# V of self-attention: 32x32 block transposes on VectorE and transfers within SBUF in place of transposes on TensorE, with reordered queues

## What was changed

Step `sp_v` on TensorE (two transposes with the identity into a PSUM bank) and on ScalarE (the copy of that bank to `a_v`) are gone. A new step on VectorE, `sp_vt`, transposes the v rows of `a_k` in blocks of 32x32 into one new buffer `a_vt`, and SyncE moves the blocks to their partitions of `a_v` by 8 transfers within SBUF for each batch. `so_pv` waits for these transfers. The orders on all engines are different from before.

```diff
-    ("sp", "v"): ("act", ("v",)),
...
+        a_vt = sb("a_vt", [P, T])
...
+        ld_v = [sem(f"ld_v{n}") for n in range(2)]
...
@@ sync
+            @element
+            def sp_v(i):
+
+                sp.wait_ge(*sp_.after("dve", "vt", i))
+                for c in range(KC):
+                    sp.wait_ge(*so.after("pe", f"pv{c}", i - 2))
+                for b in range(Q4):
+                    for g in range(2):
+                        sp.dma_start(a_v[i % 2][b * L:(b + 1) * L, :, g * L:(g + 1) * L],
+                                     a_vt[(2 + g) * L:(3 + g) * L, :].rearrange("p (t b l) -> p b t l", t=TT, b=Q4)[:, b]).then_inc(ld_v[i % 2], 16)
...
             sp.dma_start(fb2_s[:, :, :], fb2.to_broadcast([P, TT * D]).rearrange("p (t d) -> p t d", t=TT)).then_inc(ld_fb, 16)
+            sp_v(0)
+            sp_v(1)
+            sp_v(2)
+            sp_v(3)
+            sp_v(4)
+            sp_v(5)
             f2_store(0, 0)
             f2_store(0, 1)
+            sp_v(6)
             f2_store(1, 1)
             f2_store(1, 0)
+            sp_v(7)
...
@@ scalar
             def sp_k(i):
                 act.wait_ge(*sa.after("pe", "suA", i - 2))
                 act.wait_ge(*sa.after("pe", "suB", i - 2))
-                act.wait_ge(*sp_.after("pe", "v", i - 2))
+                act.wait_ge(*sp_.after("dve", "vt", i - 2))
...
-            @element
-            def sp_v(i):
-                for c in range(KC):
-                    act.wait_ge(*so.after("pe", f"pv{c}", i - 2))
-                copied(sp_, "sp", "v", i, flat(a_v[i % 2]), TT * 2 * L)
...
@@ vector
+            @element
+            def sp_vt(i):
+
+                dve.wait_ge(*sp_.after("act", "k", i))
+                if i >= 1:
+                    dve.wait_ge(ld_v[(i - 1) % 2], 16 * 2 * Q4 * ((i - 1) // 2 + 1))
+                nc.vector.transpose(a_vt[2 * L:P, :], a_k[i % 2][2 * L:P, :]).then_inc(sp_.sem["dve"], 1)
...
@@ tensor
-            @element
-            def sp_v(i):
-                free("sp", "v", i)
-                pe.wait_ge(*sp_.after("act", "k", i))
-                dst, vT = bank("sp", "v", i), a_k[i % 2]
-                for t in range(TT):
-                    last = nc.tensor.transpose(dst[:, t * 2 * L:(t + 1) * 2 * L], vT[2 * L:P, t * P:(t + 1) * P], ident[2 * L:P, 2 * L:P])
-                last.then_inc(sp_.sem["pe"], 1)
...
             def so_pv(i, c):
                 free("so", f"pv{c}", i)
-                pe.wait_ge(*sp_.after("act", "v", i))
+                pe.wait_ge(ld_v[i % 2], 16 * 2 * Q4 * (i // 2 + 1))
```

More of the change, by code:

```diff
@@ L796, in _ @@
+            f2_rms(1, 0)
             f2_quant(1, 0)
+            xp_b2(3)
             f2_scale(1, 0)
-            f1_scale(2, 1)
+            xp_b2(4)
             xp_rstd(5)
             xp_norm(5)
+            f1_scale(2, 1)
             f1_quant(3, 0)
+            xp_b2(5)
             f1_quant(3, 1)
+            f1_b2(3)
             xs_split(5, 0)
+            xs_split(5, 1)
+            f1_scale(3, 1)
+            f1_b2(2)
+            f2_rms(2, 0)
             f2_rms(2, 1)
-            xs_split(5, 1)
+            f2_quant(2, 0)
@@ L823, in _ @@
             f2_rms(3, 1)
+            f1_scale(4, 0)
+            f2_quant(3, 1)
+            f1_scale(4, 1)
             xp_rstd(7)
-            f2_quant(3, 1)
             xp_norm(7)
             f2_rms(3, 0)
-            f1_scale(4, 1)
             f2_quant(3, 0)
             f1_quant(5, 1)
-            f1_scale(4, 0)
+            f1_quant(5, 0)
+            f2_scale(3, 0)
+            xs_split(7, 0)
+            xp_b2(6)
+            f2_rms(4, 1)
+            f1_scale(5, 0)
             f1_b2(4)
-            f1_quant(5, 0)
@@ L1112, in _ @@
+            sa_exp(2, "A", 0)
             sp_q(3)
-            sa_exp(2, "A", 0)
+            sa_copy(2, "A", 1)
+            sa_copy(2, "B", 3)
+            sa_copy(2, "B", 2)
+            xs_mT(0, 0)
             sa_copy(2, "B", 0)
-            sa_copy(2, "B", 1)
-            sa_copy(2, "B", 2)
-            sa_copy(2, "A", 1)
-            sp_v(2)
-            xs_mT(0, 0)
+            xs_mT(0, 1)
             sa_copy(2, "A", 0)
-            xs_mT(0, 1)
-            sa_copy(2, "B", 3)
+            xs_exp(0, 0, 0)
@@ L1137, in _ @@
             sp_k(4)
+            sa_exp(3, "A", 0)
+            sa_exp(3, "A", 3)
             xm_relu(0, 0)
+            xm_relu(0, 1)
+            xs_mT(1, 0)
+            sa_exp(3, "A", 2)
+            sa_exp(3, "B", 2)
             sa_exp(3, "B", 3)
@@ L1184, in _ @@
+            xs_exp(2, 0, 0)
+            f1_qT(0, 0)
+            xs_mT(2, 1)
+            xs_exp(2, 0, 1)
+            xs_exp(2, 0, 3)
+            xs_exp(2, 0, 2)
+            xm_relu(1, 1)
+            sa_exp(4, "A", 0)
+            xs_exp(2, 1, 0)
+            xs_exp(2, 1, 2)
+            xs_exp(2, 1, 3)
+            xs_exp(2, 1, 1)
+            sa_exp(4, "A", 2)
+            sa_exp(4, "A", 1)
+            so_rd(3)
             sa_copy(3, "B", 1)
-            sa_exp(4, "A", 1)
-            sa_exp(4, "A", 2)
@@ L1187, in _ @@
-            sa_exp(4, "A", 0)
             sa_exp(4, "A", 3)
+            sa_exp(4, "B", 3)
+            sa_exp(4, "B", 2)
+            sa_exp(4, "B", 0)
             sa_exp(4, "B", 1)
-            sa_exp(4, "B", 3)
-            sa_exp(4, "B", 0)
-            sa_exp(4, "B", 2)
+            f1_gelu(0, 1)
+            sa_copy(4, "B", 1)
+            sa_copy(4, "B", 3)
+            sa_copy(4, "A", 0)
             f1_gelu(0, 0)
-            sa_copy(4, "B", 3)
-            sa_copy(4, "A", 1)
-            sp_xT(6)
@@ L1197, in _ @@
-            f1_gelu(0, 1)
-            sa_copy(4, "A", 0)
-            sa_copy(4, "B", 0)
-            sa_copy(4, "B", 1)
-            sa_copy(4, "B", 2)
-            f2_ssq(0, 1)
+            sa_copy(4, "B", 0)
+            f2_ssq(0, 1)
+            sp_xT(6)
+            sa_copy(4, "B", 2)
+            so_rd(4)
+            sa_copy(4, "A", 1)
+            f2_ssq(0, 0)
             f1_qT(1, 0)
-            f2_pre(2)
-            so_rd(4)
-            f2_ssq(0, 0)
             sp_q(6)
+            sa_exp(5, "B", 2)
@@ L1237, in _ @@
             sa_copy(5, "B", 2)
-            xs_mT(3, 1)
-            sa_copy(5, "B", 0)
-            sp_v(5)
-            sp_k(7)
-            so_rd(5)
-            f2_ssq(1, 0)
+            f2_ssq(1, 1)
+            f2_pre(3)
+            so_rd(5)
+            sa_copy(5, "B", 0)
+            sp_k(7)
+            xs_mT(3, 1)
+            xs_mT(4, 0)
+            sa_copy(5, "A", 0)
             sa_copy(5, "B", 3)
-            sa_copy(5, "A", 0)
-            xs_mT(4, 0)
+            xs_exp(3, 1, 0)
+            xs_exp(3, 1, 1)
             xs_exp(3, 1, 3)
             xs_exp(3, 1, 2)
-            xs_exp(3, 1, 0)
-            xs_exp(3, 1, 1)
+            f2_ssq(1, 0)
             xs_exp(4, 0, 1)
             xs_exp(4, 0, 2)
-            sp_v(6)
+            xs_exp(4, 0, 3)
             xs_exp(4, 0, 0)
-            xs_exp(4, 0, 3)
-            f2_ssq(1, 1)
             xs_mT(4, 1)
+            xm_relu(3, 0)
+            xs_exp(4, 1, 1)
+            f1_qT(2, 1)
+            xs_exp(4, 1, 2)
             f1_qT(2, 0)
-            xm_relu(3, 0)
-            xs_exp(4, 1, 2)
-            f1_qT(2, 1)
             xs_exp(4, 1, 3)
-            xs_exp(4, 1, 1)
             xs_exp(4, 1, 0)
@@ L1296, in _ @@
             xs_exp(5, 0, 0)
+            xs_exp(5, 0, 2)
+            xs_mT(5, 1)
+            f2_pre(4)
             xs_exp(5, 0, 3)
             xs_exp(5, 0, 1)
-            xs_exp(5, 0, 2)
+            xm_relu(4, 0)
+            sa_exp(7, "A", 1)
+            xs_exp(5, 1, 0)
+            xs_exp(5, 1, 2)
             f2_pre(5)
-            xm_relu(4, 0)
-            xs_mT(5, 1)
-            sa_exp(7, "A", 2)
-            sa_exp(7, "A", 0)
-            xs_exp(5, 1, 3)
-            xs_exp(5, 1, 0)
-            xs_exp(5, 1, 1)
-            xs_exp(5, 1, 2)
-            xm_relu(4, 1)
-            f1_qT(3, 0)
+            f1_qT(3, 0)
+            xs_exp(5, 1, 1)
+            xs_exp(5, 1, 3)
+            f2_hT(2, 1)
+            xm_relu(4, 1)
+            sa_exp(7, "A", 0)
+            sa_exp(7, "A", 3)
+            sa_exp(7, "A", 2)
+            xp_xT(6)
             f1_qT(3, 1)
-            sa_exp(7, "A", 3)
-            f2_hT(2, 1)
-            xp_xT(6)
+            sa_exp(7, "B", 3)
+            f2_hT(2, 0)
             sa_exp(7, "B", 1)
+            xp_q(6)
             sa_exp(7, "B", 2)
-            f2_hT(2, 0)
-            sa_exp(7, "B", 3)
-            sa_exp(7, "A", 1)
-            xp_q(6)
-            sa_copy(7, "B", 1)
             sa_exp(7, "B", 0)
-            sa_copy(7, "B", 2)
             sa_copy(7, "B", 3)
             sa_copy(7, "A", 0)
+            sa_copy(7, "B", 1)
+            sa_copy(7, "B", 2)
+            sa_copy(7, "A", 1)
             sa_copy(7, "B", 0)
             so_rd(7)
-            sa_copy(7, "A", 1)
             f1_gelu(3, 1)
+            f1_gelu(3, 0)
             f2_ssq(3, 1)
-            f1_gelu(3, 0)
```

(279 more changed lines are left out.)

764 lines of the change are left out of this document (355 added, 409 removed).

## What the kernel has to compute

```python
def attn(x, wq, wk_down, wv_down, wk_up, wv_up, wo):
    q = (x @ wq).reshape(Bq, Tq, N_KV, N_REP, HEAD_DIM)
    k_lat = (x @ wk_down).reshape(Bq, Tq, N_KV, D_LAT)      # N_KV 2, D_LAT 32
    v_lat = (x @ wv_down).reshape(Bq, Tq, N_KV, D_LAT)
    k = jnp.einsum('bkhl,ld->bkhd', k_lat, wk_up)
    v = jnp.einsum('bkhl,ld->bkhd', v_lat, wv_up)
    scores = jnp.einsum('bqhrd,bkhd->bhrqk', q, k) * scale  # causal
    probs = jax.nn.softmax(scores, axis=-1)
    y = jnp.einsum('bhrqk,bkhd->bqhrd', probs, v)
    return y.reshape(Bq, Tq, N_HEADS * HEAD_DIM) @ wo

x = x + attn(layernorm(x), ...)
x = x + xattn(layernorm(x), ctx, ...)
x = x + ffn(x, ...)
```

## The kernel as it stood

| | |
|---|---|
| time, median of 3 | 301.38 us (301.0 to 301.45) |
| span of the profiled execution (its own time is not listed apart) | 299.8 us |
| TensorE matmuls (PE) busy | 283.1 us, 94% |
| ScalarE (ACT) busy | 237.7 us, 79% |
| VectorE (DVE) busy | 224.0 us, 75% |
| GpSimd (POOL) busy | 173.0 us, 58% |
| granted TensorE clock | full in all 40 slices |
| chain that ended last, by engine | PE 71%, POOL 9%, DVE 7%, issue 6%, DMA 3%, ACT 2% |
| costliest wait of PE | 2.1 us in all, on `f_hq` of VectorE |

### Profiler output for the unedited kernel

One profiled execution on the slowest core, in us unless ns is written; L12 is line 12 of the kernel. 1 busy time (PEld: TensorE's weight loads), 2 busy tenths in 40 slices (PEclk: granted clock), 3 DMA queues, 4 the chain that ended last, 5 costly groups with the idle time before them and its releaser, 6 DMA issues.

```text
span 299.8 us, 9750 instructions
## 1 busy us (share of the span) xinstructions
PE 283.1 (94%) x3458; PEld 228.7 (76%) x3470; DVE 224.0 (75%) x423; ACT 237.7 (79%) x641; POOL 173.0 (58%) x368
## 2 busy tenths in 40 slices
PE   7897999999999999999999999999999999999664
PEld 6465777787888887779798888788878877788443
DVE  1149758585765655999948888898687979999994
ACT  0669988977289578999998769997888798698682
POOL 8234058154746691387745584526538878767861
PEclk9999999999999999999999999999999999999999
DMA  7999100000000000000000000000000000010012
GB/s 212 343 366 357 57 1 3 2 0 2 3 3 3 2 2 2 1 2 2 1 21 20 3 2 20 2 4 2 17 3 3 8 12 2 2 38 20 20 52 70
DMA packets 12103, 12.67 MB, mean 42 GB/s; under 512 B 1685, under 2 KB 11289, under 8 KB 12057
## 3 DMA queue, kind: packets, MB, share of 16 engines
q1 hardware_dynamic: 10648, 11.40, 11.6%
q10 hardware_dynamic: 1408, 0.67, 0.8%
HBM read 9.96 MB, written 2.10 MB: 40 GB/s over the span
## 4 chain that ended last, share of the span: by engine, by line
PE 71%; POOL 9%; DVE 7%; issue 6%; DMA 3%; ACT 2%; SPq 1%; DVEq 0%; POOLq 0%; ACTq 0%
PE bank L1947 8%; PE bank L2141 8%; PE bank L2150 7%; PE bank L2029 7%; PE quad L2114 5%; PE bank L2132 5%; PE quad L2008 4%; PE bank L1953 4%; PE quad L2091 3%; PE bank L2041 3%; PE bank L2170 3%; DMA xres<-in_x 3%; PE bank L2189 2%; PE bank L1941 2%; PE bank L1980 2%
## 5 line engine op out<-in xcount | busy, mean ns | idle before, releaser
L964 ACT ACTIVATE c_p<-quad 77x512 f32<-77x512 f32 x64 | 33.8, 596 | 7.3 <-PE quad L2118 7.3
L927 ACT ACTIVATE a_p<-bank 128x512 f32<-128x512 f32 x48 | 27.2, 608 | 7.7 <-PE bank L2029 7.4
L918 ACT ACTIVATE a_sB<-quad,a_nmB 128x256 f32<-128x256 f32 x64 | 29.8, 491 | 4.2 <-DVE a_nmB L1454 4.1
L2141 PE MATMUL bank<-c_y,xw_s 128*128 128x128 f32 x256 | 32.0, 278 | 0.4 <-DVE c_y L1520 0.4
L2141 PEld LDWEIGHTS bank<-c_y,xw_s 128*128 128x128 f32 x256 | 30.1, 192 | 1.4 <-issue 1.0
L2150 PE MATMUL bank<-xw_s,c_h 128*128 128x256 f32 x128 | 30.8, 383 | 0.0
L1501 DVE TENSOR_REDUCE c_nm<-quad 128x16 f32<-128x1232 f32 x16 | 23.0, 1436 | 7.6 <-PE quad L2091 7.3
L2150 PEld LDWEIGHTS bank<-xw_s,c_h 128*128 128x128 f32 x128 | 23.2, 190 | 3.1 <-ACT c_h L973 0.2
L1604 DVE SCALAR_TENSOR_TENSOR f_h<-bank,f_s,fb_s 128x512 f32<-128x512 f32 x28 | 20.4, 743 | 6.9 <-PE bank L2170 4.1
L918 ACT ACTIVATE a_sA<-a_mA,a_nmA 128x128 f32<-128x128 f32 x64 | 25.2, 411 | 0.0
L973 ACT ACTIVATE c_h<-bank,xb_s 128x128 f32<-128x128 f32 x64 | 18.3, 374 | 7.1 <-PE bank L2141 7.1
(11 more groups left out here) (167 smaller groups left out, 778.1 us busy)
## 6 DMA issues: line engine op xcount, KB each, us to landing
out<-f_o SPq DMA_DIRECT2D x16, 128.0 KB, 1.7
xres<-in_x SPq DMA_DIRECT2D x1, 1536.0 KB, 10.0
c_p<-in_wqT SPq DMA_DIRECT2D x2, 512.0 KB, 7.0
c_p<-in_wo SPq DMA_DIRECT2D x1, 1024.0 KB, 9.7
f_h<-in_fw1T SPq DMA_DIRECT2D x1, 1024.0 KB, 12.2
fw_t<-in_fw2T SPq DMA_DIRECT2D x1, 1024.0 KB, 11.2
xw_s<-in_xw SPq DMA_DIRECT2D x2, 512.0 KB, 9.4
fb_s<-in_fb SPq DMA_DIRECT2D x1, 512.0 KB, 6.4
```

What stands on the lines that cost most here:

```text
L918: nc.scalar.activation(s[:, r, c, :], scores, ACT.Exp, bias=nm[:, r, c:c + 1], accum_out=a_sum[:, qt, c, r:r + 1]).then_inc(sa.sem["act"], 1)
L927: nc.scalar.activation(dst, src, ACT.Copy).then_inc(sa.sem["act"], 1)
L964: nc.scalar.activation(c_p[0:M, :, qt * P:(qt + 1) * P].rearrange("p (c j g) t -> p c j g t", c=KC, g=Q2)[:, :, j, :, :], quad[0:M, j, :]. ...
L2141: last = mm(bank("xm", f"w1{t}", i)[:, m * P:(m + 1) * P], xw1_s[:, c, m * P:(m + 1) * P], c_y[:, t, c, :], start=c == 0, stop=c == KC - 1)
```

## Measured

Change in run time: -0.47%.

| | before | changed |
|---|---|---|
| time, median | 301.18 us (300.8 to 301.64, 11 executions) | 300.18 us (298.32 to 300.65, 11 executions) |
| ratio, 95% interval | | 0.9953 (0.9938 to 0.9968) |
| execution profiled: time, span | span 299.8 us | 299.24 us, span 297.4 us |

The kernel became faster by 0.47%, which is 1.4 us by the ratio (0.9 to 1.9) and 1.0 us by the medians. The traces differ by more, 2.4 us of span. Why they do is part of the explanation.

The account below looks back on a forecast made before the run. TensorE was taken as the bound, busy 208.5 of 210 us from 45 to 255 us. Gains of 2.0 and 0.3 us, less 0.5 us through VectorE, gave about 1.8 us less: 299.6 us, range 297.0 to 302.0 us.

Parts of the forecast that it names:

- TensorE's share: Two transposes per batch leave TensorE, 0.33 us a pair, 2.6 us in all, some 2.0 us where it is the bound.
- 0.3 us from the freed bank and ScalarE: One fill fewer per batch in the ring of four banks, and ScalarE's copies removed: about 0.3 us gained.
- 0.5 us given back through VectorE: Added VectorE block transposes, 3.6 us, mostly hide; some delay maxima and residuals TensorE waits for, costing 0.5 us.
- The transfers of batch 0, just in time: Batch 0's transfers queue behind loads ending shortly after 30 us; expected before the first product with v at 36.4 us.
- The prediction's way to a slower kernel: VectorE's 3.6 us and batch 0's late transfers stall TensorE in the first 45 us: 302.6 us; chance of slower 0.18.
- Reordered queues, a microsecond either way: Changed orders on the engines' queues may move the time by a microsecond either way; not in the sum.

## Looking back

### Why the prediction was right in its direction, and a little too large

The forecast was 299.6 us, 1.8 us less than before, in a range from 297.0 to 302.0 us. Measured were 300.18 us against 301.18 us, 1.0 us less, and a ratio of 0.9953, 1.4 us less (0.9 to 1.9).

**The main cause.** TensorE is busy 99% of the time from 45 to 255 us, and the v transposes stood in that stretch. Taking all v work out of the old kernel, with nothing in its place, took off 1.4 us (0.7 to 2.1). Doing TensorE's v transposes twice cost 1.3 us (0.8 to 1.8). Moving the v step to VectorE and transfers, with the old orders, took off 1.0 us (0.6 to 1.3), 0.6 us of it within the span. So the gain comes mainly from work taken off a full TensorE. The prediction said this too, and the step held.

**The size of TensorE's share.** The prediction counted 0.33 us for each pair of transposes, 2.6 us for eight, and 2.0 us of it where TensorE is the bound. This term was mis-sized. 0.33 us is the time from the first start to the last end, and the next matmul starts 0.26 to 0.27 us behind the pair's start. That gives 2.1 us for eight pairs and 1.6 us for the six that stand in the full stretch; behind the other two TensorE then waits for its next input, so their removal brings little. 1.4 us was measured with all v work left out. The Trainium skill ("TensorE: Matmul & The Clock Gate", section "Back-to-back issue gap") says that in a stream the spacing of matmuls, set by weight loads and matmuls together, is what counts for throughput. The trace agrees that spacing counts and not the recorded length: transposes recorded at 0.25 us each added 0.13 us to the stream for a further pair. What part the weight loads have in it was not tested.

**0.3 us from the freed bank and ScalarE.** The prediction added this for the PSUM bank that is no longer filled and the copies that ScalarE no longer makes, without a row for it. The run without any v work contains both, and its 1.4 us is already less than the 1.6 us of the transposes. Its interval (0.7 to 2.1) leaves room for 0.3 us; it was not measured apart.

**0.5 us given back through VectorE.** This fits, as far as it could be measured. With the old orders the price of VectorE and the transfers is 0.4 us, and with the new ones 0.3 us, each the difference of two ratios (0.9968 and 0.9954; 0.9953 and 0.9942) whose intervals overlap. With the new orders even the 0.3 us is in doubt: among the executions whose clock stayed above 0.99 on average, the median is 299.04 us with the v step and 299.19 us without any v work (8 each). VectorE's transposes took 3.5 us in all, against 3.6 foreseen, so most of that is hidden.

**The transfers of batch 0, just in time.** They came in time: the first product with v started at 36.1 us, with 36.3 us before. The prediction's way to a slower kernel, in which VectorE's work and these transfers hold TensorE up in the first 45 us, did not come about; in most executions TensorE was held up there by something else, the clock.

**Reordered queues, a microsecond either way.** This was left as noise, and it was the step that hid the most. Two kernels with all v work left out, one with the old orders and one with the new, show it. In their traces the new orders shorten the middle, from the first product with v to the last first-layer product, by 2.5 us (236.2 to 233.7 us), and lengthen the tail that follows by 1.5 us (26.2 to 27.7 us). They also leave TensorE idle for 2.3 us between 10 and 14 us, where it was 1.2 us before. In 15 of 23 executions of the changed kernel the granted clock was at most 0.989 on average, and these took 299.88 to 301.07 us; the other 8 took 298.25 to 299.52 us. A trace of each group shows why: in the slower one the clock fell to 0.50, the 1.2 GHz level, behind that idle time, and all that follows came 1.2 us later. With the idle time filled by nine useless matmuls the kernel took 299.36 us, 2.1 us less than before, and all six executions had the spans of the faster group. So the new orders win about 1 us when the clock stays full and nothing when it falls.

**How the parts add up.** The trace of the changed kernel is 2.4 us shorter than that of the kernel before, and its clock did not fall at the start. Its first product with v comes 0.2 us sooner. Its middle is 4.2 us shorter: 1.1 us as with all v work left out, 2.5 us as with the new orders, and 0.6 us that is not explained. Its tail is 2.0 us longer: 1.5 us by the orders and 0.5 us with the clock's fall there. The medians differ by 1.0 us only, as most executions also pay the 1.2 us at the start. So it is partly luck that the forecast came within 0.6 us of the measured time: the v step alone is worth 1.0 us and not 1.8, and the orders bring a gain and a loss of a microsecond each that the forecast did not foresee.

**The orders need the v step off TensorE.** With the new orders and v put back on TensorE the kernel took 303.96 us, 1.9 us more than before. The two transposes cannot make the whole difference to the kernel without v work, which was 1.7 us faster than before; where they were put back may, and this was not tested.

**What stays open.** In the longer tail, a GpSimd add slowed a VectorE quantisation from 0.75 to 1.69 us, but with the add moved the tail was still 28.1 us, in place of 28.2. A second quantisation, the last one, is still slowed from 0.75 to 1.10 us beside such an add, and was left as it is. The clock accounts for 0.5 us of the tail at most: it was 27.7 us with a full clock and no v work, and 27.7 us too with eight useless matmuls in the idle time ahead of the clock's fall. Which moved instruction makes the other 1.5 us was not found. Nor was it found which of the moved instructions shorten the middle, where its last 0.6 us come from, or why the clock held in 8 of 23 executions behind the same idle time.

### What to carry to other kernels

On a full engine, price a removed instruction by the distance from its start to the next one's start, not by its recorded length, and count only those that stand where the engine is full. When a change also reorders queues, divide the span by a few marks that both kernels have: here 2.4 us less was a middle that won 4.2 and a tail that lost 2.0. Idle time of TensorE early in the kernel can cost more than its length: here a fall of the clock behind some 2 us of it added 1.2 us. It did so in most executions and not in all, so look at several executions before you believe one trace.

### What was not expected of the hardware

- A 64x256 float32 block transpose on VectorE took 0.442 us and a 128x256 one 0.445 us: half the partitions bring nothing.
- Nine matmuls more at the start made the kernel faster than without them, 299.36 us against 300.18 and 300.56 us in two measurements of the kernel without them. The spans agree: 296.7 to 297.4 us, against 298.1 to 299.3 us in 15 of 23 executions.
- A VectorE quantisation of 128x1024 from float32 to float16 took 1.69 us beside a GpSimd add of 1.28 us, and 0.75 us with that add moved away. It still did not move the end. Where the quantisation started 0.05 us before the add (272.47 and 272.52 us, in the changed kernel with eight useless matmuls in the tail), it took 0.75 us and the add 1.82 us: the one that started later paid.
- A fall of the clock in the tail cost little. With the old orders the tails are 26.3 and 26.5 us with a fall and 26.2 us without one; with the new orders they are 27.7 to 28.2 us with a fall and 27.7 us without one.
- The time of an execution outside its span was 1.8 us in most, but up to 3.0 us in the changed kernel with eight useless matmuls in the tail. A gain of 0.5 us in the tail was lost in it.
